# Attention in one kernel: both token halves turned into two banks and normalised together, with the chunks in unused parts of other banks

## The chip, the cores and the metric

The kernel runs on one core of a Trainium2 chip. The metric is device time in microseconds for one execution, median of 3 runs. A core has five engines with a queue each: TensorE (PE; its weight loads are listed as PEld), VectorE (DVE), ScalarE (ACT), GpSimd (POOL) and SyncE (SP), which issues most transfers. They run their own instruction streams in order and wait for each other on semaphores.

## What is computed

64 sequences of 256 tokens (16,384 tokens, width 192) go through one block of a language model: a quantised embedding, an attention in which the score is the distance between queries, and a mixture of 16 experts with a shared one. The attention, the part that matters here:

```
def _l2_dist(Q):
    sq = jnp.sum(Q * Q, axis=-1)
    d2 = sq[..., :, None] + sq[..., None, :] - 2.0 * jnp.einsum('bhnd,bhmd->bhnm', Q, Q)
    d2 = jnp.maximum(d2, 0.0)
    return jnp.where(d2 > 0, jnp.sqrt(jnp.where(d2 > 0, d2, 1.0)), 0.0)
...
qkv = x @ W_qkv.T
...
dist = _l2_dist(Q)
attn = jax.nn.softmax(-dist * scale, axis=-1)
out = jnp.einsum('bhnm,bhmd->bhnd', attn, V)
out = out.transpose(0, 2, 1, 3).reshape(B, N, E)
return out @ W_out.T + b_out
```

with 12 heads of 16. Around it: `h = h + attn(layernorm(h))`, and then the layer norm for the experts.

## The kernel before

The program runs its stages one after another, with a barrier of all engines between them: constants, embedding and projection, `attention`, gate scores, shared expert, the choice of tokens, experts. The change lies in `attention` (L506). It works on one sequence of 256 tokens (two halves of 128, `STEPS` = 2) at a time in a software pipeline that is written out by hand: every engine has a `step(i)`, called for i = 0 to 72, in which calls stand in the order in which the engine runs them. Four ages of sequences are in one step: `i` (distances), `v` = i - 7 (values), `r` = i - 8 (normalisation), `p` = i - 9 (projection and residual). A call does nothing if its sequence is not between 0 and 63, so steps 64 to 72 have no distances.

- TensorE: `fill(i, f)`, f = 0 to 8, writes a bank of scores `d_ps[f % 3]`; `turn(v, g)` transposes the one block of exponentials that symmetry left out, into `t_ps`; `values(v, g)` multiplies by the values into `o_ps`; `turn_out(r, s)` transposes half s of the output so that tokens lie on partitions, into `x_ps`; `turn_pack(p)` transposes the split output back into `c_ps`; `project(p)` multiplies it by the output weights, again into `x_ps`.
- VectorE: `clamp(i, f)` moves each score bank to SBUF (L811), `keep_turned` (L818) copies `t_ps`, `normalise(r, s)` takes the reciprocal of the row sums (L824) and multiplies (L828), `keep_chunks(p)` copies `c_ps` (L836), `add_rows(p)` adds the residual and takes statistics (L845, L850), `aggregate(p)` finishes these (L857).
- ScalarE: `keep_out(r)` copies `o_ps` to `o_sb` (L903), then two bulk passes over 128x4608 elements: square roots (L894) in two steps, exponentials (L897) in the next two, with a table load at each turn.
- POOL: `add_bias`, `split_out(r)` (L588 to L591) makes the 16-bit high and low parts of the normalised output, which `turn_pack` waits for as `lo_done`; `norm` is the next layer norm.
- SP loads the stacks, values and rows, and stores the results.

`x_ps` is one bank and serves both halves in turn, so `turn_out(r, 1)` waits until the first half is normalised (`att_done`). PSUM has 8 banks: three `d_ps`, one `t_ps`, two `o_ps` (declared for four groups of 256, of which three are used), one `x_ps`, one `c_ps`. All are in use. Semaphores count up; `need(engine, sem, n)` waits until `sem` has reached n.

Of the kernel before, what the change touches and what calls it, by code (L numbers as in the profile page):

```python
# [21 lines left out]
F32 = mybir.dt.float32  # L22
F16 = mybir.dt.float16
# [3 lines left out]
P = 128  # L27
D = 192
REST = D - P
HEADS = 12  # L30
HD = D // HEADS
SEQ = 256
STEPS = SEQ // P
# [42 lines left out]
def need(eng, sem, value):  # L76

    if value > 0:  # L80
        eng.wait_ge(sem, value)
# [424 lines left out]
def attention(nc, k, dims, w_out, b_out, stack_dram, v_dram, h_dram, h1_dram, pack_dram):  # L506
# [11 lines left out]
    NB, group = dims["NB"], dims["group"]  # L518
# [4 lines left out]
    W = 3 * P  # L523
    FILLS = 3 * HEADS // 4
    with Mem(nc, "att") as m:
# [18 lines left out]
        d_ps = [m.bank(f"d_ps{i}") for i in range(3)]  # L544
        t_ps = m.bank("t_ps")[:].rearrange("p (h n) -> p h n", n=P)
        o_ps = m.ps("o_ps", [P, 4, SEQ], F32)
        x_ps = m.bank("x_ps")
        c_ps = m.bank("c_ps", F16)[:].rearrange("p (c n) -> p c n", n=SEQ)
        (dist_mm, clamped, rooted, exped, turned, e10_done, pv_done, o_done, ot_done, recip_done, att_done,
         hi_done, lo_done, xt_done, chunks_done, wo_done, h1_done, hb_done) = (m.sem(x) for x in (  # L550
             "dist_mm", "clamped", "rooted", "exped", "turned", "e10_done", "pv_done", "o_done", "ot_done",
# [18 lines left out]
        def _(pool):  # L570
# [12 lines left out]

            def split_out(t):
                if t.live(NB):
                    pool.wait_ge(att_done, t.times(2, 2))
                    need(pool, xt_done, t.times(1, 0))
                    nc.gpsimd.tensor_copy(pack[:, :, 0:D], att[:]).then_inc(hi_done, 1)  # L588
                    pool.wait_ge(hi_done, t.times(1, 1))
                    nc.gpsimd.tensor_tensor(pack[:, :, D:2 * P], att[:, :, P:D], pack[:, :, P:D], ALU.subtract)  # L590
                    nc.gpsimd.tensor_tensor(pack[:, :, 2 * P:PACK], att[:, :, 0:P], pack[:, :, 0:P],  # L591
                                            ALU.subtract).then_inc(lo_done, 1)
# [94 lines left out]
        def _(pe):  # L687
# [49 lines left out]
                                     start=False, stop=True, skip_group_check=True)  # L737
                last.then_inc(pv_done, 1)

            def turn_out(r, s):  # L740
                if r.live(NB):
                    if s == 0:
                        pe.wait_ge(o_done, r.times(1, 1))
                        need(pe, h1_done, r.times(1, 0))
                    else:
                        pe.wait_ge(att_done, r.times(2, 1))
                    for g in range(3):
                        last = pe.transpose(x_ps[:, g * P:(g + 1) * P], o_sb[:, g, s * P:(s + 1) * P], k["eye32"][:])
                    last.then_inc(ot_done, 1)

            def turn_pack(r):
                if r.live(NB):
                    pe.wait_ge(lo_done, r.times(1, 1))
                    need(pe, chunks_done, r.times(1, 0))
                    for s in range(STEPS):
                        for c in range(3):
                            last = pe.transpose(c_ps[:, c, s * P:(s + 1) * P], pack[:, s, c * P:(c + 1) * P], k["eye16"][:])
                    last.then_inc(xt_done, 1)

            def project(r):  # L760
                if r.live(NB):
                    pe.wait_ge(chunks_done, r.times(1, 1))
                    pe.wait_ge(att_done, r.times(2, 2))
                    for s in range(STEPS):
                        for c, (w, x) in enumerate(CHUNKS):
                            last = pe.matmul(x_ps[:, s * D:(s + 1) * D], chunks[:, x, s * P:(s + 1) * P], w_out[:, w, :],
                                             start=c == 0, stop=c == len(CHUNKS) - 1)
                    last.then_inc(wo_done, 1)

            def step(i):  # L770
                v, r, p = i.back(lag), i.back(out), i.back(post)
                fill(i, 0)
                fill(i, 1)
                turn(v, 0)
                fill(i, 2)
                turn_pack(p)
                fill(i, 3)
                turn(v, 1)
                values(v, 0)
                fill(i, 4)  # L780
                project(p)
                fill(i, 5)
                turn(v, 2)
                values(v, 1)
                fill(i, 6)
                turn_out(r, 0)
                fill(i, 7)
                values(v, 2)
                turn_out(r, 1)
                fill(i, 8)  # L790

            run_steps(NB, 0, post, step)
# [2 lines left out]
        def _(dve):  # L795
# [21 lines left out]
                    need(dve, pv_done, v.times(3, g - 1))  # L817
                    nc.vector.tensor_copy(e10[:, (v.slot(2) + g) % 2], t_ps).then_inc(e10_done, 1)  # L818

            def normalise(r, s):  # L820
                if r.live(NB):
                    dve.wait_ge(ot_done, r.times(2, s + 1))
                    heads = x_ps[:, 0:W].rearrange("p (h d) -> p h d", d=32)
                    nc.vector.reciprocal(recip[:, s, :], heads[:, :, HD]).then_inc(recip_done, 1)  # L824
                    dve.wait_ge(recip_done, r.times(2, s + 1))
                    if s == 0:
                        need(dve, lo_done, r.times(1, 0))
                    nc.vector.tensor_tensor(att[:, s, :].rearrange("p (h d) -> p h d", d=HD), heads[:, :, 0:HD],  # L828
                                            recip[:, s, :, None].to_broadcast([P, HEADS, HD]),
                                            ALU.mult).then_inc(att_done, 1)  # L830

            def keep_chunks(r):
                if r.live(NB):
                    dve.wait_ge(xt_done, r.times(1, 1))
                    need(dve, wo_done, r.times(1, 0))
                    nc.vector.tensor_copy(chunks[:], c_ps[:, 0:3, :]).then_inc(chunks_done, 1)  # L836

            def add_rows(r):
                if r.live(NB):
                    a = r.slot(2)  # L840
                    dve.wait_ge(wo_done, r.times(1, 1))
                    dve.wait_ge(hb_done, r.times(1, 1))
                    need(dve, h1_out[a], r.use(2, 16, 0))
                    need(dve, xn_done, r.times(1, -1))
                    nc.vector.scalar_tensor_tensor(out=h1[:, a], in0=x_ps[:, 0:STEPS * D].rearrange("p (s d) -> p s d", d=D),  # L845
                                                   scalar=inv, in1=hb[:, a], op0=ALU.mult, op1=ALU.add).then_inc(h1_done, 1)
                    dve.wait_ge(h1_done, r.times(1, 1))
                    need(dve, aggr_done, r.times(1, 0))
                    for s in range(STEPS):
                        last = nc.vector.bn_stats(stats[:, s, :], h1[:, a, s, :])  # L850
                    last.then_inc(stat_done, 1)
# [8 lines left out]
            def step(i):  # L860
# [10 lines left out]
                keep_turned(v, 2)  # L871
                add_rows(p)
                clamp(i, 6)
                normalise(r, 0)
                aggregate(p)
                clamp(i, 7)
                normalise(r, 1)
                clamp(i, 8)

            run_steps(NB, 0, post, step)  # L880
# [2 lines left out]
        def _(act):  # L883
# [15 lines left out]
            def keep_out(v):  # L899
                if v.live(NB):  # L900
                    act.wait_ge(pv_done, v.times(3, 3))
                    need(act, ot_done, v.times(2, 0))
                    nc.scalar.copy(o_sb[:], o_ps[:, 0:3, :]).then_inc(o_done, 1)  # L903

            def step(i):
# [892 lines left out]
```

## Time and profile before

| | |
|---|---|
| median of 3 runs | 2781.57 us (2781.57 to 2786.21) |
| the profiled execution | 2784.72 us, span 2783.0 us |
| busy: PE, DVE, ACT, POOL | 91%, 72%, 56%, 48% of the span |
| busy in 500 to 900 us (attention): PE, DVE, ACT, POOL | 357.4, 385.4, 362.4, 272.1 of 400 us |

All instruction rows come from the one profiled execution. A row in order of time gives start and duration in us, the engine, the line, what is written and read, how many instructions are merged in the row, and in brackets how long the engine was idle before it and what ended that. Recorded durations on one engine can overlap a little, so the cost of an instruction on its engine is better read from start to start.

### The profile page before, as it was taken

The page shows a single profiled execution, that of the slowest core. Times are in us where ns is not written, and L with a number is a line of the kernel's source. Part 1 is how long each engine was busy: PE and PEld are TensorE (multiplying, and loading weights), DVE is VectorE, ACT ScalarE, POOL GpSimd, SP SyncE. Part 2 cuts the span into 40 slices and gives each one's busy share as a digit, 9 for nine tenths or more (in the row PEclk, how much of TensorE's full clock was granted, in tenths as well). Part 3 has the DMA queues.
Part 4 walks back from the last instruction along what each step waited for, and adds up shares of the span by engine and source line. Part 5 has one row for each costly group of instructions (what it writes and reads, how often), then busy time and mean ns, then how long its engine had stood idle before and what let it go on. Part 6 is the DMA issues. An engine that isn't in the chain of part 4 may idle for free. (4 is left out here: it accounts for less than half of the span.)

```text
span 2783.0 us, 61058 instructions
## 1 busy us (share of the span) xinstructions
PE 2527.3 (91%) x23384; PEld 1637.3 (59%) x23384; DVE 1991.4 (72%) x4430; ACT 1558.6 (56%) x2043; POOL 1324.5 (48%) x1557
## 2 busy tenths in 40 slices
PE   5898688888888858999948999999999999999997
PEld 3555266666666547666625666666666666666664
DVE  6888699999999735888845666666666665666653
ACT  5787488998999913333323444444444444444443
POOL 6787146666666750000004454554545454554453
PEclk9999699999999979999968999999999999999998
DMA  5666566766666335222233333333334343343222
GB/s 146 196 205 198 119 143 158 155 161 161 155 155 164 106 98 171 83 84 83 84 86 74 73 73 75 70 56 59 74 72 73 74 73 63 51 76 69 41 43 23
DMA packets 245186, 286.62 MB, mean 103 GB/s; under 512 B 45344, under 2 KB 217760, under 8 KB 244896
## 3 DMA queue, kind: packets, MB, share of 16 engines
q1 hardware_dynamic: 189600, 217.67, 29.3%
q0 software_dynamic: 55296, 65.05, 14.5%
q8 instruction: 186, 3.05, 0.5%
q14 instruction: 104, 0.85, 0.1%
HBM read 179.32 MB, written 103.28 MB: 102 GB/s over the span
## 5 line engine op out<-in xcount | busy, mean ns | idle before, releaser
L1557 POOL DMA_INDIRECT out<-experts_y,experts_ids x256 | 403.9, 1578 | 410.7 <-DVE experts_y L1656 352.1
L998 ACT CAST experts_h_hi<-experts_h_ps 128x512 f16<-128x512 f32 x384 | 225.1, 586 | 509.9 <-DVE experts_h_ps L1008 509.9
L962 PE MATMUL experts_g_ps<-experts_chunks,experts_wgu 128*128 128x512 f16 x1920 | 478.1, 380 | 1.6 <-ACT experts_chunks L987 1.6
L962 PE MATMUL experts_u_ps<-experts_chunks,experts_wgu 128*128 128x512 f16 x1920 | 478.3, 380 | 0.0
L1008 DVE SCALAR_TENSOR_TENSOR experts_h_ps<-experts_u_ps,experts_silu 128x512 f32<-128x512 f32 x384 | 268.1, 698 | 268.4 <-PE experts_u_ps L962 251.7
L977 PE MATMUL experts_y_ps<-experts_wd,experts_h_hi 128*128 128x192 f16 x3072 | 411.9, 246 | 2.6 <-DVE experts_h_lo L1016 1.2
L1016 DVE TENSOR_TENSOR experts_h_lo<-experts_h_ps,experts_h_hi 128x512 f16<-128x512 f32 x384 | 265.0, 690 | 205.0 <-ACT experts_h_hi L998 205.0
L811 DVE TENSOR_SCALAR att_dist<-att_d_ps 128x512 f32<-128x512 f32 x576 | 376.7, 679 | 27.1 <-PE att_d_ps L704 15.2
L977 PE MATMUL experts_y_ps<-experts_wd,experts_h_lo 128*128 128x192 f16 x1536 | 377.9, 246 | 0.0
L1544 POOL DMA_INDIRECT experts_rows<-packs,experts_ids x256 | 250.0, 976 | 265.7 <-DVE experts_ids L1640 112.8
L977 PEld LDWEIGHTS experts_y_ps<-experts_wd,experts_h_hi 128*128 128x128 f16 x3072 | 276.5, 98 | 107.1 <-DVE experts_h_lo L1016 38.4
L995 ACT ACTIVATE experts_silu<-experts_g_ps 128x512 f32<-128x512 f32 x384 | 230.1, 599 | 180.0 <-PE experts_g_ps L962 178.1
L962 PEld LDWEIGHTS experts_u_ps<-experts_chunks,experts_wgu 128*128 128x128 f16 x1920 | 186.9, 98 | 231.2 <-DVE experts_h_ps L1008 7.7
L894 ACT ACTIVATE att_dist<-att_dist 128x4608 f32<-128x4608 f32 x64 | 255.6, 4040 | 32.2 <-DVE att_dist L811 32.0
L962 PEld LDWEIGHTS experts_g_ps<-experts_chunks,experts_wgu 128*128 128x128 f16 x1920 | 180.9, 98 | 145.9 <-issue 3.2
L897 ACT ACTIVATE att_dist<-att_dist 128x4608 f32<-128x4608 f32 x64 | 255.3, 4040 | 0.2
L1330 POOL MEMSET choose_less<- 128x128 f16 x1 | 0.2, 206 | 384.3 <-POOLq L99 384.3
L699 PE MATMUL att_d_ps<-att_moving,att_fixed 128*128 128x256 f16 x768 | 145.7, 288 | 28.3 <-DMA att_fixed<-stack 26.5
L977 PEld LDWEIGHTS experts_y_ps<-experts_wd,experts_h_lo 128*128 128x128 f16 x1536 | 150.3, 98 | 0.0
L260 POOL DMA_INDIRECT emb_row<-in_emb,emb_picked x128 | 130.0, 1016 | 36.9 <-issue 19.6
L818 DVE COPY att_e<-att_t_ps 128x512 f32<-128x512 f32 x192 | 130.9, 682 | 17.1 <-PE att_t_ps L714 17.1
L606 POOL TENSOR_SCALAR att_work<-att_h,att_mv,att_rstd 128x192 f32<-128x192 f32 x128 | 128.8, 1015 | 6.7
(211 smaller groups left out, 4752.4 us busy)
## 6 DMA issues: line engine op xcount, KB each, us to landing
att_moving<-stack SPq DMA_DIRECT2D x128, 192.0 KB
att_fixed<-stack SPq DMA_DIRECT2D x256, 96.0 KB
values<-emb_vals SPq DMA_DIRECT2D x64, 204.0 KB
att_vals<-values SPq DMA_DIRECT2D x64, 204.0 KB
h<-emb_h SPq DMA_DIRECT2D x64, 192.0 KB
att_hb<-h SPq DMA_DIRECT2D x64, 192.0 KB, 2.5
h<-att_h SPq DMA_DIRECT2D x64, 192.0 KB, 2.7
packs<-att_xpack SPq DMA_DIRECT2D x64, 192.0 KB, 3.0
```

The costliest lines, as they stand in the source:

```text
L699: last = pe.matmul(d_ps[kind][:, j * SEQ:(j + 1) * SEQ], fixed[:, a, h, 0:P], moving[:, a, h, :], start=True, stop=True)
L811: nc.vector.tensor_scalar(into, d_ps[kind][:].rearrange("p (h n) -> p h n", n=SEQ if kind < 2 else P), 0.0, None, ALU.min).then_inc(clampe ...
L894: nc.scalar.activation(whole, whole, ACT.Sqrt, scale=-2.0).then_inc(rooted, 1)
L897: nc.scalar.activation(whole, whole, ACT.Exp, scale=-float(HD) ** -0.5).then_inc(exped, 1)
L962: last = pe.matmul(ps[:], w[:, s, f * P:(f + 1) * P], chunks[:, x, :], start=c == 0, stop=c == len(CHUNKS) - 1)
L977: last = pe.matmul(self.y_tile(t), h[:, f % 3, cols], wd[:, f, part, :], start=f == 0 and c == 0 and t % 2 == 0, stop=f == self.nf - 1 and ...
L995: self.nc.scalar.activation(self.silu[:, s], self.g_ps[:], ACT.Silu, scale=1.0 / SPLIT).then_inc(self.silu_done, 1)
L998: self.nc.scalar.copy(self.h_hi[:, f % 3], self.h_ps[:]).then_inc(self.hi_done, 1)
L1008: self.nc.vector.scalar_tensor_tensor(out=self.h_ps[:], in0=self.u_ps[:], scalar=1.0 / SPLIT, in1=self.silu[:, s], op0=ALU.mult, op1=ALU.m ...
L1016: self.nc.vector.tensor_tensor(self.h_lo[:, f % 3], self.h_ps[:], self.h_hi[:, f % 3], ALU.subtract).then_inc(self.lo_done, 1)
L1544: nc.gpsimd.indirect_dma_start(out=rows[:, a, s, :], out_offset=None, in_=pack_dram, in_offset=bass.IndirectOffsetOnAxis(ap=ids[:, t.slot( ...
L1557: nc.gpsimd.indirect_dma_start(out=out_dram, in_=y[:, a, s, :], in_offset=None, compute_op=ALU.add, out_offset=bass.IndirectOffsetOnAxis(a ...
```

## The change

`x_ps` becomes two banks, one for each half of the tokens. `turn_out(r)` transposes both halves at once, `normalise(r)` handles both with one reciprocal and one multiply, placed after `clamp(i, 7)`, and `aggregate` follows it. The bank for this is that of `c_ps`: the chunks now lie in the unused fourth group of `o_ps` (two of them) and in the unused last 128 words of the first bank of `x_ps` (one). `keep_chunks` becomes two copies, and `turn_pack`, which now writes into a bank that `keep_out` reads, waits for `o_done` of the sequence after its own.

```diff
-        x_ps = m.bank("x_ps")
-        c_ps = m.bank("c_ps", F16)[:].rearrange("p (c n) -> p c n", n=SEQ)
+        x_ps = m.ps("x_ps", [P, STEPS, 512], F32)
+        c_ps = [o_ps[:, 3, 0:P].bitcast(F16), o_ps[:, 3, P:SEQ].bitcast(F16), x_ps[:, 0, W:512].bitcast(F16)]
...
-                    pool.wait_ge(att_done, t.times(2, 2))
+                    pool.wait_ge(att_done, t.times(1, 1))
...
-            def turn_out(r, s):
+            def turn_out(r):
                 if r.live(NB):
-                    if s == 0:
-                        pe.wait_ge(o_done, r.times(1, 1))
-                        need(pe, h1_done, r.times(1, 0))
-                    else:
-                        pe.wait_ge(att_done, r.times(2, 1))
-                    for g in range(3):
-                        last = pe.transpose(x_ps[:, g * P:(g + 1) * P], o_sb[:, g, s * P:(s + 1) * P], k["eye32"][:])
+                    pe.wait_ge(o_done, r.times(1, 1))
+                    need(pe, h1_done, r.times(1, 0))
+                    for s in range(STEPS):
+                        for g in range(3):
+                            last = pe.transpose(x_ps[:, s, g * P:(g + 1) * P], o_sb[:, g, s * P:(s + 1) * P], k["eye32"][:])
                     last.then_inc(ot_done, 1)
...
                     pe.wait_ge(lo_done, r.times(1, 1))
-                    need(pe, chunks_done, r.times(1, 0))
+                    need(pe, chunks_done, r.times(2, 0))
+                    need(pe, o_done, min(r.c + 2, NB))
                     for s in range(STEPS):
                         for c in range(3):
-                            last = pe.transpose(c_ps[:, c, s * P:(s + 1) * P], pack[:, s, c * P:(c + 1) * P], k["eye16"][:])
+                            last = pe.transpose(c_ps[c][:, s * P:(s + 1) * P], pack[:, s, c * P:(c + 1) * P], k["eye16"][:])
...
-            def normalise(r, s):
+            def normalise(r):
                 if r.live(NB):
-                    dve.wait_ge(ot_done, r.times(2, s + 1))
-                    heads = x_ps[:, 0:W].rearrange("p (h d) -> p h d", d=32)
-                    nc.vector.reciprocal(recip[:, s, :], heads[:, :, HD]).then_inc(recip_done, 1)
-                    dve.wait_ge(recip_done, r.times(2, s + 1))
-                    if s == 0:
-                        need(dve, lo_done, r.times(1, 0))
-                    nc.vector.tensor_tensor(att[:, s, :].rearrange("p (h d) -> p h d", d=HD), heads[:, :, 0:HD],
-                                            recip[:, s, :, None].to_broadcast([P, HEADS, HD]),
+                    dve.wait_ge(ot_done, r.times(1, 1))
+                    heads = x_ps[:, :, 0:W].rearrange("p s (h d) -> p s h d", d=32)
+                    nc.vector.reciprocal(recip[:], heads[:, :, :, HD]).then_inc(recip_done, 1)
+                    dve.wait_ge(recip_done, r.times(1, 1))
+                    need(dve, lo_done, r.times(1, 0))
+                    nc.vector.tensor_tensor(att[:].rearrange("p s (h d) -> p s h d", d=HD), heads[:, :, :, 0:HD],
+                                            recip[:, :, :, None].to_broadcast([P, STEPS, HEADS, HD]),
                                             ALU.mult).then_inc(att_done, 1)
...
-                    nc.vector.tensor_copy(chunks[:], c_ps[:, 0:3, :]).then_inc(chunks_done, 1)
+                    nc.vector.tensor_copy(chunks[:, 0:2], o_ps[:, 3].bitcast(F16).rearrange("p (c n) -> p c n", n=SEQ)
+                                          ).then_inc(chunks_done, 1)
+                    nc.vector.tensor_copy(chunks[:, 2], c_ps[2]).then_inc(chunks_done, 1)
...
-                    need(act, ot_done, v.times(2, 0))
+                    need(act, ot_done, v.times(1, 0))
```

VectorE, from `add_rows` to the first clamp of the next step, before (`att_x_ps` is the bank of the turned output, `att_d_ps` that of the scores):

```order
L845 SCALAR_TENSOR_TENSOR att_h<-att_x_ps,att_hb 128x384
L850 BN_STATS att_stats<-att_h 128x6 x2
L811 TENSOR_SCALAR att_dist<-att_d_ps 128x2x256
L824 RECIPROCAL att_recip<-att_x_ps 128x12
L828 TENSOR_TENSOR att_att<-att_x_ps,att_recip 128x192
L857 BN_AGGR att_mv<-att_stats 128x2 x2
L811 TENSOR_SCALAR att_dist<-att_d_ps 128x2x256
L824 RECIPROCAL att_recip<-att_x_ps 128x12
L828 TENSOR_TENSOR att_att<-att_x_ps,att_recip 128x192
L811 TENSOR_SCALAR att_dist<-att_d_ps 128x4x128
L811 TENSOR_SCALAR att_dist<-att_d_ps 128x2x256 x2
```

The same place on VectorE after, and on to the copies of the chunks:

```order
L844 SCALAR_TENSOR_TENSOR att_h<-att_x_ps,att_hb 128x384
L849 BN_STATS att_stats<-att_h 128x6 x2
L809 TENSOR_SCALAR att_dist<-att_d_ps 128x2x256 x2
L822 RECIPROCAL att_recip<-att_x_ps 128x24
L825 TENSOR_TENSOR att_att<-att_x_ps,att_recip 128x384
L856 BN_AGGR att_mv<-att_stats 128x2 x2
L809 TENSOR_SCALAR att_dist<-att_d_ps 128x4x128
L809 TENSOR_SCALAR att_dist<-att_d_ps 128x2x256 x2
L816 COPY att_e<-att_t_ps 128x512
L809 TENSOR_SCALAR att_dist<-att_d_ps 128x4x128
L833 COPY att_chunks<-att_o_ps 128x512
L835 COPY att_chunks<-att_x_ps 128x256
```

The clamps 6 and 7 now stand side by side, one pair of instructions does the work of two, and the aggregate has moved behind it.

TensorE, from fill 6 to fill 8, before:

```order
L699 MATMUL att_d_ps<-att_moving,att_fixed 128x256 x2
L748 MATMUL att_x_ps<-top_eye,att_o_sb 128x128 x3
L699 MATMUL att_d_ps<-att_moving,att_fixed 128x256 x2
L728 MATMUL att_o_ps<-att_dist,att_vals 32x256 x4
L732 MATMUL att_o_ps<-att_e,att_vals 32x128 x4
L736 MATMUL att_o_ps<-att_dist,att_vals 32x128 x4
L748 MATMUL att_x_ps<-top_eye,att_o_sb 128x128 x3
L704 MATMUL att_d_ps<-att_moving,att_fixed 128x128 x4
```

The same on TensorE after:

```order
L699 MATMUL att_d_ps<-att_moving,att_fixed 128x256 x2
L746 MATMUL att_x_ps<-top_eye,att_o_sb 128x128 x6
L699 MATMUL att_d_ps<-att_moving,att_fixed 128x256 x2
L728 MATMUL att_o_ps<-att_dist,att_vals 32x256 x4
L732 MATMUL att_o_ps<-att_e,att_vals 32x128 x4
L736 MATMUL att_o_ps<-att_dist,att_vals 32x128 x4
L704 MATMUL att_d_ps<-att_moving,att_fixed 128x128 x4
```

All six transposes of the output now stand ahead of fill 7, and none is left ahead of fill 8.

## Rows read from the trace of the kernel before

**Rows 1.** Table by stretches; columns: stretch, length, busy time (count) per engine, clock, DMA share, GB/s
```profile
500.00:900.00 400.00, 357.41 (x5046) 255.18 (x5034) 385.36 (x855) 362.40 (x137) 272.10 (x426) 1.00 0.66 158
...
980.00:1032.00 52.00, 31.01 (x346) 21.16 (x344) 19.23 (x54) 2.40 (x3) 36.54 (x57) 0.70 0.20 66
```

**Rows 2.** One steady step in order of time: start, duration, instruction, idle before
```profile
702.40 1.88 DVE L811 TENSOR_SCALAR att_dist<-att_d_ps 128x512 f32<-128x512 f32 x3
...
704.25 0.51 PE L757 MATMUL att_c_ps<-top_eye,att_pack 128*128 128x128 f16 x6 [0.72 <-POOL att_pack L591]
...
704.92 0.42 PEld L714 LDWEIGHTS att_t_ps<-top_eye,att_dist 128*128 128x128 f32 x4 [0.23 <-DVE att_e L818]
...
707.58 0.39 PE L704 MATMUL att_d_ps<-att_moving,att_fixed 128*128 128x128 f16 x4
...
708.00 0.69 DVE L811 TENSOR_SCALAR att_dist<-att_d_ps 128x512 f32<-128x512 f32 x1 [0.27 <-PE att_d_ps L704]
...
709.90 0.52 PE L748 MATMUL att_x_ps<-top_eye,att_o_sb 128*128 128x128 f32 x3 [0.16 <-DVE att_h L845]
...
710.26 0.38 PE L699 MATMUL att_d_ps<-att_moving,att_fixed 128*128 128x256 f16 x2
710.32 0.68 DVE L811 TENSOR_SCALAR att_dist<-att_d_ps 128x512 f32<-128x512 f32 x1
...
710.91 0.22 DVE L824 RECIPROCAL att_recip<-att_x_ps 128x12 f32<-128x12 f32 x1
...
711.17 0.36 DVE L828 TENSOR_TENSOR att_att<-att_x_ps,att_recip 128x192 f32<-128x192 f32 x1
...
711.45 0.24 DVE L857 BATCH_NORM_AGGREGATE att_mv<-att_stats 128x2 f32<-128x6 f32 x2
711.58 0.31 PEld L748 LDWEIGHTS att_x_ps<-top_eye,att_o_sb 128*128 128x128 f32 x3 [0.21 <-DVE att_att L828]
...
711.60 0.66 DVE L811 TENSOR_SCALAR att_dist<-att_d_ps 128x512 f32<-128x512 f32 x1
...
711.97 0.39 PE L704 MATMUL att_d_ps<-att_moving,att_fixed 128*128 128x128 f16 x4
...
712.18 0.23 DVE L824 RECIPROCAL att_recip<-att_x_ps 128x12 f32<-128x12 f32 x1
...
712.22 0.80 ACT L903 COPY att_o_sb<-att_o_ps 128x768 f32<-128x768 f32 x1 [1.64 <-PE att_x_ps L748]
...
712.44 0.36 DVE L828 TENSOR_TENSOR att_att<-att_x_ps,att_recip 128x192 f32<-128x192 f32 x1
...
712.71 1.88 DVE L811 TENSOR_SCALAR att_dist<-att_d_ps 128x512 f32<-128x512 f32 x3
```

**Rows 3.** Groups by line and shape, VectorE, 500 to 900 us
```profile
L845 DVE SCALAR_TENSOR_TENSOR att_h<-att_x_ps,att_hb 128x384 f32<-128x384 f32 x39 | 21.4, 549 | 0.0
L836 DVE COPY att_chunks<-att_c_ps 128x768 f16<-128x768 f16 x38 | 20.8, 548 | 0.0
```

**Rows 4.** ScalarE in order of time, from 939 us
```profile
939.19 0.80 ACT L903 COPY att_o_sb<-att_o_ps 128x768 f32<-128x768 f32 x1 [1.64 <-PE att_x_ps L748]
...
949.19 0.78 ACT L903 COPY att_o_sb<-att_o_ps 128x768 f32<-128x768 f32 x1
...
957.75 0.78 ACT L903 COPY att_o_sb<-att_o_ps 128x768 f32<-128x768 f32 x1
...
968.02 0.80 ACT L903 COPY att_o_sb<-att_o_ps 128x768 f32<-128x768 f32 x1 [0.19 <-PE att_x_ps L748]
```

**Rows 5.** A tail step in order of time
```profile
979.44 0.51 PE L757 MATMUL att_c_ps<-top_eye,att_pack 128*128 128x128 f16 x6 [1.99 <-POOL att_pack L591]
...
985.68 0.52 PE L748 MATMUL att_x_ps<-top_eye,att_o_sb 128*128 128x128 f32 x3 [0.33 <-DVE att_h L845]
...
987.72 0.23 DVE L824 RECIPROCAL att_recip<-att_x_ps 128x12 f32<-128x12 f32 x1 [0.71 <-PE att_x_ps L748]
...
987.99 0.36 DVE L828 TENSOR_TENSOR att_att<-att_x_ps,att_recip 128x192 f32<-128x192 f32 x1
```

More of the change, by code:

```diff
@@ L761, in project @@
                 if r.live(NB):
-                    pe.wait_ge(chunks_done, r.times(1, 1))
-                    pe.wait_ge(att_done, r.times(2, 2))
+                    pe.wait_ge(chunks_done, r.times(2, 2))
+                    pe.wait_ge(att_done, r.times(1, 1))
                     for s in range(STEPS):
                         for c, (w, x) in enumerate(CHUNKS):
-                            last = pe.matmul(x_ps[:, s * D:(s + 1) * D], chunks[:, x, s * P:(s + 1) * P], w_out[:, w, :],
+                            last = pe.matmul(x_ps[:, s, 0:D], chunks[:, x, s * P:(s + 1) * P], w_out[:, w, :],
                                              start=c == 0, stop=c == len(CHUNKS) - 1)
@@ L785, in step @@
                 fill(i, 6)
-                turn_out(r, 0)
+                turn_out(r)
                 fill(i, 7)
                 values(v, 2)
-                turn_out(r, 1)
                 fill(i, 8)
@@ L844, in add_rows @@
                     need(dve, xn_done, r.times(1, -1))
-                    nc.vector.scalar_tensor_tensor(out=h1[:, a], in0=x_ps[:, 0:STEPS * D].rearrange("p (s d) -> p s d", d=D),
+                    nc.vector.scalar_tensor_tensor(out=h1[:, a], in0=x_ps[:, :, 0:D],
                                                    scalar=inv, in1=hb[:, a], op0=ALU.mult, op1=ALU.add).then_inc(h1_done, 1)
@@ L873, in step @@
                 clamp(i, 6)
-                normalise(r, 0)
+                clamp(i, 7)
+                normalise(r)
                 aggregate(p)
-                clamp(i, 7)
-                normalise(r, 1)
                 clamp(i, 8)
```

## The prediction

> **What bounds the kernel now.** I read the head of the page first, then a table by stretches, then the instructions of one repeated step in order of time. At the head of the page TensorE has the largest busy share, but that is an average over stages, and the change touches the attention stage alone (about 296 to 1031 us of the span). In that stage's steady part VectorE is busy 385.4 of 400 us, ScalarE 362.4, TensorE 357.4, and the granted clock of TensorE is 1.00 [rows 1]. So VectorE is the candidate; the order of time shows how tight it is. One step lasts 712.71 - 702.40 = 10.31 us [rows 2]. In it VectorE waits visibly only once, 0.27 us ahead of `clamp(i, 5)`, for TensorE's `fill(i, 5)`. What stands behind it closes the loop that sets the step: VectorE does clamp 8, clamp 0, clamp 1 and `keep_turned(v, 0)`; TensorE then runs without a pause from `turn(v, 1)` (704.92) to `fill(i, 5)` (707.58 + 0.39); then VectorE again, `clamp(i, 5)`, `keep_turned(v, 2)`, `add_rows`, `clamp(i, 6)`, both normalisations, `clamp(i, 8)`. What VectorE does between 704.9 and 708.0 has 0.27 us to spare; what it does from 708.00 on is paid in full. ScalarE, by contrast, sat idle 1.64 us ahead of `keep_out` in this step [rows 2].
>
> **Normalising once instead of twice (on the path).** Before, from the start of `clamp(i, 6)` to the start of `clamp(i, 8)` is 712.71 - 710.32 = 2.39 us. By the starts in [rows 2] this is: clamp 6 0.59, reciprocal 0.26, multiply 0.28, aggregate 0.15, clamp 7 0.58, reciprocal 0.26, multiply 0.27. After, the same work is clamp 6, clamp 7, one reciprocal of 24 elements, one multiply of 384, aggregate. The price of an element read from PSUM: a clamp of 512 takes 0.68 us, `add_rows` on 384 takes 0.549 [rows 2, 3], so 0.13 us for 128, about 1.02 ns each. The reciprocal becomes 0.26 + 12 x 1.02 ns = 0.27, the multiply 0.27 + 192 x 1.02 ns = 0.47 from start to start. So without any wait: 0.59 + 0.58 + 0.27 + 0.47 + 0.15 = 2.06 us, 0.33 less.
>
> **The other half of the same edit: `fill(i, 7)` comes later.** The three transposes of the second half now stand ahead of `fill(i, 7)` in TensorE's queue. Three such transposes took 0.36 us from the first one's start to the next instruction (709.90 to 710.26) and 0.39 at the other place (711.58 to 711.97). I take 0.38. Fill 7 then ends at 710.64 + 0.38 = 711.02; VectorE starts a clamp about 0.03 after the fill's end (707.97 to 708.00), so at 711.05, where `clamp(i, 7)` could start at 710.32 + 0.59 = 710.91. A new wait of 0.14 us. The path is 2.20 us and the step gains **0.19 us**. Fill 8 starts 0.38 - 0.21 = 0.17 us later than before at most (the second turn's wait for the first normalisation, 0.21 in [rows 2], is gone) and would end near 712.5; the new clamp 8 starts at 710.32 + 2.20 = 712.52, so it is just covered.
>
> The page VectorE: DVE Perf Modes of the Trainium skill, in its section on the TRN2 errata, gives an instruction that reads PSUM a fixed 120 cycles of 0.96 GHz plus one per element (an estimate of 0.125 us saved for each merged instruction, 0.25 in all against my 0.33). By that page the step would gain 0.11 us and the steady part 6 us; the row of the multiply of 192 (0.358 us, where the page's form gives 0.325) lies above it, so I keep the rows.
>
> **Chunks in three places.** `keep_chunks` was one copy of 768 two-byte elements, 0.548 us [rows 3]. The next instruction starts some 0.08 us ahead of a recorded end (710.32 + 0.68 against 710.91), so that is 0.47 from start to start. With a fixed part of 0.549 - 384 x 1.02 ns = 0.16 us, an element cost 0.51 ns. Copies of 512 and 256 then take 0.42 and 0.29, and from start to start 0.08 less each, 0.55 in sum: 0.08 more. It lies in the stretch with 0.27 to spare, so it costs nothing in a steady step; without that cover 0.08. Bounds: nothing at all below; above, both copies at the four-byte rate, 512 x 1.02 + 256 x 1.02 ns + 2 x 0.08 = 0.94, 0.47 more than now, of which 0.20 stick out. I take the lower price because the row of the old copy shows the fast rate for the same type and contiguous elements.
>
> **The new wait in `turn_pack`.** It waits for ScalarE's `keep_out` of the same step, since the chunks now share a bank with the third group of `o_ps`. Behind it on TensorE stand fill 3, `turn(v, 1)`, `values(v, 0)`, fill 4, and all of the loop above; VectorE waits for those. `keep_out` starts at 712.22 and takes 0.80, so it ends at 713.02, while `turn_pack` is ready about 1.85 us after clamp 8 starts (702.40 to 704.25), at 714.56. 1.5 us of cover. ScalarE itself needs 968.02 - 0.19 - 957.75 = 10.08 us for a step with a table load and 957.75 - 949.19 = 8.56 for one without [rows 4], in turn; the new step of 10.12 us holds both. Cost zero.
>
> **POOL.** `split_out` starts after the last multiply as before; TensorE waited 0.72 us for its `lo_done` at `turn_pack` (704.25). That wait is not what ends last: VectorE's e10 copy, after clamp 8, clamp 0 and clamp 1, lets `turn(v, 1)` go at 704.92, and its weight load waited 0.23 us for that copy. Now the aggregate stands between multiply and clamp 8 on VectorE, so POOL gets 0.15 us of lead more. `aggregate` moves back by about 0.9 us, but POOL reads it only after the split, over 2 us later. No DMA is issued by a moved step, and SP's waits (`pv_done`, `h1_done`, `dist_mm`) keep their order. Zero.
>
> **How often.** The fills run in steps 0 to 63, the turned outputs in 8 to 71: 56 steps have both, 56 x 0.19 = 10.6 us.
>
> **The tail.** In the last eight steps, without fills, the chain runs multiply, POOL's split, `turn_pack`, `project`, `add_rows`, `turn_out`, normalise. Before, the second reciprocal starts at 987.72 after a wait of 0.71 and the multiply ends at 987.99 + 0.36 = 988.35; the first transposes start at 985.68 [rows 5]. After, six transposes end about 0.52 + 0.38 = 0.90 later, at 986.58, the reciprocal follows at 986.62, the multiply at 986.89 and ends at 987.45: 0.90 us a step. In the first four tail steps ScalarE is still at its bulk work, and `turn_pack` must now wait for its `keep_out`. Its own chain from 939.19 on is 10.0 + 8.56 + 10.08 + 8.56 us (the starts at 949.19 and 957.75 had no idle ahead of them [rows 4]), so the fifth `keep_out` starts at 976.4 and ends at 977.2, and the `turn_pack` behind it cannot be sooner; four times 0.90 would put it at 979.44 - 3.6 = 975.8 [rows 5]. So these steps give 2.2 us. Four more steps give 3.6, and the split copies, uncovered in the last two, cost 0.2: together about 5.5 us, between 2 and 8, because TensorE ran part of this stretch at its lower level, 1.2 GHz (granted clock 0.70 from 980 to 1032 [rows 1]).
>
> **Sum.** 10.6 + 5.5 = 16.1 us. The profiled execution took 2784.72 us, 3.15 above the median of the runs; from it 2768.6, from the median of 2781.57 us **2765.5 us**, which I give.
>
> **Rivals.** (1) Fill 7 is not late: if transposes to a fresh bank let the fill slip in sooner, the gain is the full 0.33 a step, 18.5 + 5.5: 2757.6 us. Against it are both distances of 0.36 and 0.39. (2) The copies lose the fast rate: 0.20 a step sticks out and eats the 0.19; the tail is left: about 2777 us, no difference. Against it is the row of the old copy. (3) **Slower**: the three added transposes hold fill 7 back not by the distance between them (0.12) but by their own recorded duration, 0.27 each (three overlapping ones are recorded as 0.52 us at 709.90: two distances of 0.12 and one duration of about 0.27). Fill 7 then ends at 710.64 + 0.82 = 711.46 and clamp 7 starts at 711.49, 0.58 late where 0.33 is gained: 0.25 us more a step, 14 us, less about 3 of tail, since the transposes eat there too: 2792 us. It decides from 0.19 us a transpose on, where the wait eats the whole 0.33. Against it is that the next fill started 0.36 after the first of three. The page TensorE: Matmul & The Clock Gate of the Trainium skill, in its part on the PE-mode transpose, gives about 275 ns for one; the rows agree with 0.273 as a duration, but not as a distance. (4) The new wait binds in the steady part too: it must make `keep_out` end 1.5 us later than above. Then ScalarE's 9.3 us on average (10.08 and 8.56 in turn) is still under the step, so a single late one is made up: at worst the steady gain halves, 2771 us.
>
> **How the numbers follow.** What a measurement can tell from no change is about 0.2%, 5.6 us: faster ends at 2776, slower begins at 2787.1. Forecast 2765.5 with its neighbours and (4), 0.62 + 0.06; rival (1) 0.10; rival (2), or a loop that I did not see that takes the steady gain, 0.14; rival (3) or another price of two-bank reads 0.08. One in a hundred of the forecast's own cases falls within 0.2% too. The range reaches from rival (1) to just beyond rival (2), 2757 to 2778. Faster 0.77, same 0.15, slower 0.08.
>
> **What would show it.** A step near 10.12 us; `clamp(i, 7)` with a wait of about 0.14 us for L699; a reciprocal near 0.24 us and a multiply near 0.55; two copies of 0.42 and 0.29; the wait ahead of clamp 5 shrunk to about 0.19; no wait of TensorE for L903's line in steady steps, one in the tail. It is wrong if clamp 7 waits over 0.3 us, if the multiply on two banks takes over 0.7, or if a wait for `keep_out` shows at `turn_pack` between 400 and 900 us.

## The result, and the profile after

| | before | after |
|---|---|---|
| median of 4 runs each | 2781.57 us (2779.64 to 2786.21) | 2763.97 us (2761.30 to 2766.82) |
| the profiled execution | 2784.72 us, span 2783.0 | 2761.30 us, span 2759.3 |

The ratio is 0.9936, with a 95% interval of 0.992 to 0.9952: faster by 0.64%, 17.6 us, where 16.1 was forecast, and the time lies inside the predicted range. The two profiled executions are 23.7 us of span apart, though. Cut at three events, they show where (the third is VectorE's first instruction that adds up the output of the shared expert, L1231 before and L1229 after):

| us | start to the first `keep_out` | to TensorE's first instruction of the gate stage | to the first output of the shared expert | to the end |
|---|---|---|---|---|
| before | 362.8 | 673.7 | 69.7 | 1676.8 |
| after | 363.3 | 655.1 | 64.8 | 1676.1 |

The attention part gives 18.6 us. The part behind it, the gate stage and the start of the shared expert, which the change doesn't touch, shows 4.9 less. Over all the profiled executions (table behind the experiments) it lies between 66.3 and 69.7 us with the attention in one bank, and between 64.8 and 69.4 with the two banks. So 18.6 is what the change has to explain, and I take 4.9 for the difference of two executions.

The table by stretches, first line as in [rows 1] (stretch, length, busy time and count of PE, PEld, DVE, ACT and POOL, granted clock, DMA share, GB/s), then four tail steps, each from one `keep_out` to the next, of after:

```profile
500.00:900.00 400.00, 363.14 (x5137) 257.89 (x5136) 388.96 (x828) 368.85 (x139) 275.35 (x432) 1.00 0.68 160
...
958.70:967.81 9.11, 7.86 (x103) 5.72 (x104) 3.99 (x11) 8.66 (x4) 4.68 (x8) 0.81 0.12 35
967.81:976.02 8.21, 6.78 (x107) 4.88 (x108) 4.71 (x13) 0.80 (x2) 7.00 (x12) 1.00 0.31 94
976.02:984.23 8.21, 6.77 (x107) 4.88 (x107) 4.71 (x13) 0.80 (x2) 7.00 (x12) 1.00 0.33 101
984.23:992.43 8.20, 6.70 (x106) 4.74 (x105) 4.70 (x13) 0.79 (x1) 6.98 (x12) 1.00 0.22 68
```

VectorE is still the busiest in the steady part, 389.0 of 400 us. The steady step, in order of time, of after (it answers to [rows 2]):

```profile
697.26 1.85 DVE L809 TENSOR_SCALAR att_dist<-att_d_ps 128x512 f32<-128x512 f32 x3
...
702.84 0.69 DVE L809 TENSOR_SCALAR att_dist<-att_d_ps 128x512 f32<-128x512 f32 x1 [0.21 <-PE att_d_ps L704]
...
704.74 0.85 PE L746 MATMUL att_x_ps<-top_eye,att_o_sb 128*128 128x128 f32 x6 [0.16 <-DVE att_h L844]
...
705.16 1.37 DVE L809 TENSOR_SCALAR att_dist<-att_d_ps 128x512 f32<-128x512 f32 x2
...
705.42 0.38 PE L699 MATMUL att_d_ps<-att_moving,att_fixed 128*128 128x256 f16 x2
...
706.45 0.30 DVE L822 RECIPROCAL att_recip<-att_x_ps 128x24 f32<-128x24 f32 x1
...
706.78 0.56 DVE L825 TENSOR_TENSOR att_att<-att_x_ps,att_recip 128x384 f32<-128x384 f32 x1
...
706.88 0.80 ACT L901 COPY att_o_sb<-att_o_ps 128x768 f32<-128x768 f32 x1 [1.47 <-PE att_o_ps L736]
...
707.25 0.24 DVE L856 BATCH_NORM_AGGREGATE att_mv<-att_stats 128x2 f32<-128x6 f32 x2
...
707.41 1.85 DVE L809 TENSOR_SCALAR att_dist<-att_d_ps 128x512 f32<-128x512 f32 x3
...
709.10 0.28 PE L756 MATMUL att_o_ps<-top_eye,att_pack 128*128 128x128 f16 x2 [0.57 <-POOL att_pack L591]
```

Clamp 8 of the step ahead starts at 697.26, so the step lasts 707.41 - 697.26 = 10.15 us. Over 22 steps, from `keep_out` to `keep_out`, it is 10.149 (706.88 to 930.16), against 10.317 before (712.22 to 939.19 [rows 2, 4]): 0.168 less, times 56 steps 9.4 us. From clamp 6 to clamp 8 it is now 707.41 - 705.16 = 2.25 us, where it was 2.39: clamps 6 and 7 take 1.29 to the reciprocal's start, against 0.59 + 0.58 = 1.17 without a wait, so clamp 7 waited 0.12 for fill 7; then the reciprocal 0.33 from start to start, the multiply 0.47, the aggregate 0.16. The six transposes of `turn_out` hold fill 7 for 705.42 - 704.74 = 0.68 us. `turn_pack` (709.10) waits for POOL as it did, and not for `keep_out`.

The groups of VectorE by line and shape, 500 to 880 us, of after (they answer to [rows 3]):

```profile
L825 DVE TENSOR_TENSOR att_att<-att_x_ps,att_recip 128x384 f32<-128x384 f32 x38 | 21.2, 558 | 1.3
...
L833 DVE COPY att_chunks<-att_o_ps 128x512 f16<-128x512 f16 x37 | 15.3, 412 | 0.0
L822 DVE RECIPROCAL att_recip<-att_x_ps 128x24 f32<-128x24 f32 x38 | 11.3, 297 | 0.0
L835 DVE COPY att_chunks<-att_x_ps 128x256 f16<-128x256 f16 x37 | 10.3, 278 | 0.0
```

In the tail, from the last steady `keep_out` (930.16; before 939.19 [rows 4]) to the gate stage, after needs 88.2 us and before 97.3: 9.1 less. ScalarE in order of time, of after, beside [rows 4]:

```profile
930.16 0.80 ACT L901 COPY att_o_sb<-att_o_ps 128x768 f32<-128x768 f32 x1 [1.47 <-PE att_o_ps L736]
940.16 0.78 ACT L901 COPY att_o_sb<-att_o_ps 128x768 f32<-128x768 f32 x1
948.72 0.78 ACT L901 COPY att_o_sb<-att_o_ps 128x768 f32<-128x768 f32 x1
958.70 0.78 ACT L901 COPY att_o_sb<-att_o_ps 128x768 f32<-128x768 f32 x1
967.81 0.80 ACT L901 COPY att_o_sb<-att_o_ps 128x768 f32<-128x768 f32 x1 [0.46 <-PE att_o_ps L736]
976.02 0.80 ACT L901 COPY att_o_sb<-att_o_ps 128x768 f32<-128x768 f32 x1 [7.41 <-PE att_o_ps L736]
```

The three starts from 940.16 to 958.70 have no idle ahead of them: ScalarE's bulk passes set the steps that end there. The start at 967.81 waited 0.46 us for TensorE. The table by stretches of the tail of before, from `keep_out` to `keep_out`:

```profile
957.75:968.02 10.27, 7.98 (x105) 5.65 (x106) 4.62 (x13) 10.05 (x6) 7.03 (x11) 0.83 0.26 76
968.02:977.11 9.09, 6.77 (x109) 4.88 (x107) 4.86 (x14) 8.68 (x3) 7.02 (x11) 1.00 0.29 91
977.11:987.78 10.67, 8.35 (x109) 5.88 (x108) 4.87 (x14) 0.80 (x2) 7.02 (x11) 0.84 0.24 72
987.78:998.43 10.65, 8.33 (x109) 5.74 (x107) 4.96 (x14) 0.80 (x1) 7.02 (x11) 0.84 0.25 82
998.43:1009.10 10.67, 8.26 (x106) 5.47 (x103) 4.96 (x14) 0.80 (x2) 7.02 (x11) 0.84 0.17 49
```

The first four steps take 37.92 us before (939.19 to 977.11) and 37.65 after (930.16 to 967.81), the next three 31.99 and 24.62. In these three TensorE did the same kind of work at a granted clock of 0.84 before and 1.00 after. The one step of before at 1.00 that ScalarE did not set (968.02 to 977.11) took 9.09 us. So the shorter chain is 9.09 - 8.21 = 0.88 us a step, and the rest of 10.67 - 8.21, 1.58 us, goes with the clock.

### The profile page after: what moved, and what is told of

Read it like the earlier page. It is cut to its first block and busy times, and to the rows that moved or that the text cites. A ratio compares the mean times of both kernels' runs of the same rounds, so it can differ in the third digit from the quotient of the medians.

```text
span 2759.3 us, 60995 instructions
## 1 busy us (share of the span) xinstructions
PE 2516.9 (91%) x23384; PEld 1629.6 (59%) x23384; DVE 1984.1 (72%) x4366; ACT 1557.7 (56%) x2043; POOL 1322.2 (48%) x1557
```

## The experiments

What the page of the profile can't tell apart is: whether the 0.168 us is the merged pair of instructions less the wait for fill 7, whether the two added costs (wait, second copy) are as hidden as they look, and what the clock did for the tail.

**The changed kernel again, unaltered.**

> The changed kernel once more, unaltered, as the measure for the others. Theory A (the steady steps give 0.17 us each, 56 times, and the tail gives the rest, whose size hangs on TensorE's granted clock there): the steady step is 10.15 us again, while the tail (from the first bulk-free keep_out to the gate stage) may differ by some us from the first profile. Theory B (the tail's clock is part of the change's effect): the three bulk-free tail steps are 8.21 us again at a granted clock of 1.00. Time about 2764 us.

Measured: 2764.12 us, ratio 0.9941 (0.9927 to 0.9954). The step is 10.15 us again, the three late tail steps 8.21, 8.21 and 8.20 us, the attention part 655.5. The result and both of its parts repeat.

**Fill 7 ahead of the transposes.**

```diff
                 fill(i, 6)
-                turn_out(r)
                 fill(i, 7)
+                turn_out(r)
```

> The changed kernel, but TensorE does fill 7 ahead of the six transposes. Theory A: VectorE's clamp 7 waited 0.12 us for fill 7 (from clamp 6 to the reciprocal 1.29 us, of which two clamps make 1.17); that wait goes, the steady step falls from 10.15 to about 10.03, 56 x 0.12 = 6.7 us less, about 2757 us. Rival: the 0.12 us are something else (the reciprocal reading two banks starts late), or the transposes now come later and the reciprocal waits for them: step 10.15 or more, no gain.

Measured: 2754.59 us, ratio 0.9906 (0.9891 to 0.9921), which lies wholly below the interval of the changed kernel run beside it (from 0.9927 on). In order of time, of this kernel:

```profile
697.61 0.84 PE L746 MATMUL att_x_ps<-top_eye,att_o_sb 128*128 128x128 f32 x6
...
698.03 1.27 DVE L809 TENSOR_SCALAR att_dist<-att_d_ps 128x512 f32<-128x512 f32 x2
...
699.22 0.30 DVE L822 RECIPROCAL att_recip<-att_x_ps 128x24 f32<-128x24 f32 x1
...
700.18 1.26 DVE L809 TENSOR_SCALAR att_dist<-att_d_ps 128x512 f32<-128x512 f32 x2
```

Clamps 6 and 7 now take 1.19 us instead of 1.29: the wait for fill 7 is gone. The transposes start with no idle ahead of them, since fill 7 fills the 0.16 us in which they waited for `add_rows`. The step is 10.05 us and the attention part 649.7, 5.8 less than in the kernel above, where 6.7 was expected. The medians are 9.5 apart; the 3.7 beyond that I put down to the spread of executions. The wait was real, and one exchanged pair of calls takes it away. Of all kernels that ran, this has the lowest median.

**The changed banks and order, but two halves in `normalise`.** The new banks, the order of `turn_out` and the wait stay; the reciprocal and the multiply are split again, in a row.

```diff
-                    nc.vector.reciprocal(recip[:], heads[:, :, :, HD]).then_inc(recip_done, 1)
...
+                    for s in range(STEPS):
+                        heads = x_ps[:, s, 0:W].rearrange("p (h d) -> p h d", d=32)
+                        nc.vector.reciprocal(recip[:, s, :], heads[:, :, HD]).then_inc(recip_done, 1)
+                        dve.wait_ge(recip_done, r.times(2, s + 1))
...
```

> The changed kernel with its banks and its order, but the normalisation as two reciprocals of 12 and two multiplies of 192 in a row instead of one of each. Theory A (the gain is the fixed cost of two fewer instructions on VectorE): 2 x (0.26 + 0.27) = 1.06 us in place of 0.33 + 0.47 = 0.80, 0.26 more a step, 56 times, and about 2 us in the tail: about 2780 us, back to the time of before. Rival (the gain is the round trip between VectorE and TensorE that fell away, whatever the number of instructions): within 3 us of the changed kernel, about 2765.

Measured: 2778.29 us, ratio 0.9985 (0.9975 to 0.9996). VectorE in order of time, of this kernel:

```profile
690.40 1.37 DVE L809 TENSOR_SCALAR att_dist<-att_d_ps 128x512 f32<-128x512 f32 x2
691.68 0.22 DVE L824 RECIPROCAL att_recip<-att_x_ps 128x12 f32<-128x12 f32 x1
691.94 0.36 DVE L826 TENSOR_TENSOR att_att<-att_x_ps,att_recip 128x192 f32<-128x192 f32 x1
692.21 0.22 DVE L824 RECIPROCAL att_recip<-att_x_ps 128x12 f32<-128x12 f32 x1
692.47 0.36 DVE L826 TENSOR_TENSOR att_att<-att_x_ps,att_recip 128x192 f32<-128x192 f32 x1
692.75 0.24 DVE L857 BATCH_NORM_AGGREGATE att_mv<-att_stats 128x2 f32<-128x6 f32 x2
692.90 1.85 DVE L809 TENSOR_SCALAR att_dist<-att_d_ps 128x512 f32<-128x512 f32 x3
...
700.81 1.36 DVE L809 TENSOR_SCALAR att_dist<-att_d_ps 128x512 f32<-128x512 f32 x2
```

Reciprocals and multiplies take 692.75 - 691.68 = 1.07 us, where the merged pair takes 707.25 - 706.45 = 0.80. The step is 10.41 us (690.40 to 700.81): 0.26 more than with the merge, 0.10 more than before. So merging is worth 0.26 us, not 0.33, and the new order without the merge loses 56 x 0.10 = 5.6 us in the steady part. The kernel is still 4 us faster than before: its tail takes 88.6 us against 97.3, with late steps of 8.46 and 8.47 us at a granted clock of 1.00. So nearly the whole gain of the tail comes without the merge: a late step goes from 9.09 to 8.46 us at the same clock as the transposes of the second half no longer stand behind `values(v, 2)`, and the merge adds the 0.25 down to 8.21. In the step of [rows 5] they start 987.14 - 985.68 = 1.46 us behind those of the first half (TensorE, before):

```profile
987.14 0.55 PE L748 MATMUL att_x_ps<-top_eye,att_o_sb 128*128 128x128 f32 x3
```

**The new wait alone, on the kernel before.**

```diff
...
                     need(pe, chunks_done, r.times(1, 0))
+                    need(pe, o_done, min(r.c + 2, NB))
```

> The kernel before with the added wait alone: turn_pack waits for keep_out of the next sequence. Theory A (there is 1.5 us of cover in a steady step, and in the tail of before keep_out ends 0.6 us or more ahead of turn_pack): no difference, 2781 us within 2. Rival (the wait costs something each step, which the change hides in its gain): 0.05 us or more a step, 2784 us or more.

Measured: 2783.22 us, ratio 1.0005 (0.9996 to 1.0015). Between 500 and 880 us `turn_pack` waits for POOL alone, as before. The attention part is 675.2 us, 1.5 more than before, all of it in the tail (98.8 us). The wait is free in the steady part. The 1.5 is not its doing either: in this tail too `turn_pack` waits for POOL alone, and the kernel of the next experiment, which lacks the wait, has a tail of 98.9. Both have five tail steps at a granted clock of 0.82 to 0.84, where the profiled execution of before has four.

**The second copy of the chunks alone, on the kernel before.**

```diff
-                    nc.vector.tensor_copy(chunks[:], c_ps[:, 0:3, :]).then_inc(chunks_done, 1)
+                    nc.vector.tensor_copy(chunks[:, 0:2], c_ps[:, 0:2, :]).then_inc(chunks_done, 1)
+                    nc.vector.tensor_copy(chunks[:, 2], c_ps[:, 2, :]).then_inc(chunks_done, 1)
...
```

> The kernel before with the copy of the chunks alone in two pieces (512 and 256 two-byte elements). Theory A (0.08 to 0.13 us more on VectorE, inside the 0.27 us that it waits for fill 5 anyway): the wait ahead of clamp 5 shrinks to about 0.2, the step stays 10.31 us, the time within 2 us of before. Rival (each further instruction is paid): 0.06 us or more a step, 3.5 us or more, about 2786 us.

Measured: 2783.86 us, ratio 1.0005 (0.9994 to 1.0016); the step stays at 10.31 us. VectorE's groups, 500 to 880 us, of this kernel:

```profile
L811 DVE TENSOR_SCALAR att_dist<-att_d_ps 128x512 f32<-128x512 f32 x332 | 219.1, 678 | 7.7 <-PE att_d_ps L704 7.7
...
L836 DVE COPY att_chunks<-att_c_ps 128x512 f16<-128x512 f16 x37 | 15.3, 414 | 0.0
L837 DVE COPY att_chunks<-att_c_ps 128x256 f16<-128x256 f16 x37 | 10.4, 280 | 0.0
```

The wait of clamp 5 for fill 5 falls from 0.27 us to 7.7 / 37 = 0.21: the added 0.07 us eats waiting time and nothing else, as in the changed kernel (0.21 at 702.84).

**Idle matmuls in the tail, before and after.** From step 64 on, eight matmuls a step whose results nobody reads stand ahead of `turn_pack`, where TensorE waits for POOL. They change no other work; they give TensorE something to do in its pauses. The edit is the same in both kernels:

```diff
+            def keep_busy(i):
+                if i.c >= NB:
+                    need(pe, clamped, NB * FILLS)
+                    for j in range(8):
+                        pe.matmul(d_ps[j % 3][:, 0:SEQ], fixed[:, 0, j, 0:P], moving[:, 0, j, :], start=True, stop=True)
...
                 fill(i, 2)
+                keep_busy(i)
                 turn_pack(p)
```

On the kernel before:

> The kernel before, with eight idle matmuls (results unused) a step, from step 64 on, in the pause in which TensorE waits for POOL ahead of turn_pack. Theory A (the tail steps of before take 10.66 us instead of 9.09 because TensorE's granted clock falls in each, and what lifts it is TensorE's activity): the granted clock stays at 1.00, the bulk-free steps fall to 9.1 us, three to four times 1.57, some 5 to 7 us less, about 2776 us. Rival (the clock falls for another reason, or its fall is not what makes the steps long): steps of 10.66 us again, no gain or some us more for the added matmuls.

On the changed kernel:

> The changed kernel with the same idle matmuls in its tail. Theory A (its bulk-free tail steps already run at 1.00, 8.21 us each, only one earlier step and the last one are at a lower clock): 1 to 3 us less than the changed kernel, about 2762 us; the advantage over the kernel before with the same matmuls shrinks to about 12 us. Rival (the tail gain has nothing to do with the clock): the distance between the two pairs stays 18 us.

Measured: 2777.52 us, ratio 0.9981 (0.997 to 0.9992), and 2760.99 us, ratio 0.9924 (0.991 to 0.9939). The stretches between the `keep_out`s of the tail, of the kernel before with idle matmuls:

```profile
967.14:975.70 8.56, 7.18 (x112) 5.46 (x113) 4.45 (x13) 8.56 (x5) 6.56 (x11) 1.00 0.23 73
975.70:984.03 8.33, 6.89 (x110) 4.95 (x108) 4.14 (x12) 0.79 (x3) 6.88 (x11) 1.00 0.24 71
984.03:993.11 9.08, 7.64 (x117) 5.63 (x115) 4.86 (x14) 0.80 (x1) 7.00 (x11) 1.00 0.34 96
993.11:1002.20 9.09, 7.65 (x117) 5.60 (x115) 4.87 (x14) 0.80 (x2) 7.00 (x11) 1.00 0.21 66
```

The granted clock is 1.00 in all of them, and the steps of 10.67 us have become 9.08 and 9.09, with the unchanged chain. The tail shrinks from 97.3 to 89.4 us, 7.9 less, with none of the change in it. On the changed kernel the tail goes from 88.2 and 88.7 (two executions) to 87.9: there was next to nothing left to win. In these records the chain itself is worth only 89.4 - 87.9 = 1.5 us of tail. At full clock ScalarE alone sets the first four steps of the kernel before, and its fifth `keep_out` starts 37.09 us behind the first (938.61 to 975.70); TensorE has run ahead by then, and the step from 975.70 takes 8.33 us. In the changed kernel with idle matmuls `turn_pack` waits for `keep_out` three times here, 3.3 us in all, and the fifth starts after 37.65. So at full clock the new wait may cost some tenths of a us in the tail; no run has it alone at that clock.

The medians say this less sharply. The idle matmuls bring the kernel before 4.5 us (2782.0 to 2777.5); the interval of its ratio spans 2.2 to 8.3, which just takes in 7.9. The distance between the two busy kernels is 16.5 us, where the attention parts of their profiled executions differ by 665.7 - 654.8 = 10.9. By the attention parts the forecast of this pair (12) holds; by the medians the rival (18) is nearer, and their intervals leave room for both. That the clock carries a good part of the tail's gain is shown; how much of it, 4.5 us or 7.9, is not settled.

**Both together: fill 7 first, with idle matmuls.**

> The changed kernel with fill 7 ahead of the transposes and the idle matmuls in the tail, both. If the two add up: 2754.6 us less what the idle matmuls gave the changed kernel, about 2752 us. Rival: with steps of 10.05 us ScalarE's table steps (10.08) begin to bind and the sum falls short by some us.

Measured: 2755.79 us, ratio 0.9904 (0.9888 to 0.9919), no different from fill 7 first alone. About 2752 was expected. Its attention part is the shortest of all, 648.9 us, but only 0.8 shorter: with the changed banks the late steps of the tail were at full clock already. The rival, that ScalarE begins to bind, is not what shows: the step is 10.05 us in both.

**Where the reciprocal's price comes from.** On the kernel before, each reciprocal of 12 elements takes the neighbouring column too, so that it works on 24 elements of one bank; the multiply reads the same 12 results as before.

```diff
-                    nc.vector.reciprocal(recip[:, s, :], heads[:, :, HD]).then_inc(recip_done, 1)
+                    nc.vector.reciprocal(recip[:, s], heads[:, :, HD - 1:HD + 1]).then_inc(recip_done, 1)
...
```

> The kernel before, each of its reciprocals over 24 elements (12 row sums and their 12 neighbours) of the one bank, results of the neighbours unused. Theory A (an element of a reciprocal costs 6 ns, six times one of a copy or multiply: 0.226 us for 12, 0.298 for 24): the reciprocal takes 0.30 us as in the changed kernel. Rival (the changed kernel's 0.298 comes from reading two banks): 0.24 us. The whole may be some 8 us longer (0.14 a step) under A, 1 us under the rival.

Measured, one execution of each: 2796.36 us beside 2785.42 for the kernel before; the attention part is 684.2 us, 10.5 more than before. The group of the reciprocal in this kernel:

```profile
L824 DVE RECIPROCAL att_recip<-att_x_ps 128x24 f32<-128x24 f32 x74 | 22.2, 300 | 0.0
```

0.300 us on one bank, 0.297 on two: the number of elements sets it, not the second bank. The reciprocals of 12 elements took 0.225 us in the experiment with two copies, so each of the further twelve costs 0.075 / 12 = 6 ns.

The parts of every profiled execution, cut as in the first table:

| us | to first `keep_out` | attention | gates | to the end | tail in attention |
|---|---|---|---|---|---|
| before | 362.8 | 673.7 | 69.7 | 1676.8 | 97.3 |
| after | 363.3 | 655.1 | 64.8 | 1676.1 | 88.2 |
| after again | 358.7 | 655.5 | 68.2 | 1676.5 | 88.7 |
| fill 7 first | 359.3 | 649.7 | 64.9 | 1676.3 | 88.3 |
| two halves | 360.9 | 669.6 | 67.9 | 1676.2 | 88.6 |
| wait only | 360.2 | 675.2 | 67.2 | 1676.6 | 98.8 |
| two copies only | 361.0 | 675.1 | 67.9 | 1676.2 | 98.9 |
| before, idle matmuls | 362.4 | 665.7 | 68.2 | 1676.7 | 89.4 |
| after, idle matmuls | 361.6 | 654.8 | 65.3 | 1675.9 | 87.9 |
| fill 7, idle matmuls | 365.1 | 648.9 | 69.4 | 1676.2 | 87.5 |
| reciprocal of 24 | 367.6 | 684.2 | 66.3 | 1676.6 | 99.6 |

## Why the prediction came out as it did

- **The bound.** VectorE's loop sets the steady step, and what stands behind clamp 5 is paid in full. Moving 0.10 us on it (fill 7 first) moved the step by 0.10; adding 0.27 us (two halves) moved it by 0.26; adding 0.07 ahead of clamp 5 (two copies) moved nothing. As stated.
- **Normalising once.** Forecast 0.33 us less, measured 0.26. The multiply came out at 0.47 from start to start as worked out. The step that failed is "the reciprocal becomes 0.26 + 12 x 1.02 ns = 0.27": it took the price of an element from clamps and `add_rows`, whereas a reciprocal's element costs 6 ns. It measured 0.33. By the rows the multiply saved 0.08 (0.55 to 0.47) and the reciprocal 0.19 (0.52 to 0.33). The Trainium skill (VectorE: DVE Perf Modes, section on the TRN2 errata) gives an instruction that reads PSUM a fixed 120 cycles, from which I had the estimate of 0.125 us for each merge and 0.25 in all. This trace agrees with its sum and with neither of its parts, so that it came nearer than my own sum is luck.
- **Fill 7 late.** Forecast a wait of 0.14 us, measured 0.12 (0.10 by the kernel without it), since the six transposes take 0.68 us and not the 0.74 of my sum (709.90 to 710.64). Rival (3) asked for 0.27 us between transposes; 0.68 / 6 = 0.11 answers it, while a single one is still recorded as 0.27 or so (0.85 - 5 x 0.115). Rival (1) is excluded by the same rows: the fill did not slip in sooner until it was moved.
- **Step.** 0.168 us where 0.19 was forecast, 9.4 us where 10.6. Of it 0.14 lies between clamp 6 and clamp 8 (2.39 to 2.25), 0.02 between clamp 8 and clamp 5, which no experiment explains.
- **Chunks, wait, POOL.** Copies of 412 and 278 ns (forecast 0.42 and 0.29), no effect alone: rival (2) falls. No wait for `keep_out` in steady steps: rival (4) falls. POOL's order cost nothing.
- **The tail.** Forecast 5.5 us, measured 9.1. This is the term that was mis-sized, in two steps with opposite signs. That `turn_pack` waits for `keep_out` here was right: three times in after, 6.0 us in all, the longest in the first of these rows (TensorE in order of time; the second is the `turn_pack` behind the fifth `keep_out`):

```profile
959.62 0.27 PE L756 MATMUL att_o_ps<-top_eye,att_pack 128*128 128x128 f16 x2 [2.89 <-ACT att_o_sb L901]
...
969.43 0.28 PE L756 MATMUL att_o_ps<-top_eye,att_pack 128*128 128x128 f16 x2 [1.10 <-POOL att_pack L591]
```

"So these steps give 2.2 us" let ScalarE's chain alone place the fifth `keep_out` and the `turn_pack` behind it, 38.0 us behind the last steady `keep_out` (977.2 - 939.19). In after it came at 39.27 (969.43 - 930.16), before at 40.25 (979.44 - 939.19): 0.98 gained. ScalarE's passes took what I had said. But the `turn_pack` that waited for `keep_out` until 959.62 set TensorE going late, at a granted clock of 0.81 (958.70 to 967.81), so that the fifth `keep_out` had to wait for TensorE and started at 37.65 us instead of 37.2, and POOL's split, not `keep_out`, came last ahead of the `turn_pack` behind it. From there on the forecast was 3.4, "four more steps give 3.6" less 0.2 for the copies, and the gain was 8.1. The chain was right (0.88 us a step at equal clock, forecast 0.90), but the step left out that TensorE stays at its upper level, 2.4 GHz, in the shorter steps: the three steps of [rows 5]'s kind went from 10.67 to 8.21 us, 7.37 in sum, and what follows up to the gate stage adds 0.7. I had named the clock as an uncertainty, from a granted 0.70 in [rows 1], and did not carry it through. A late step in after, of the normalisation and the rows around it:

```profile
982.31 0.85 PE L746 MATMUL att_x_ps<-top_eye,att_o_sb 128*128 128x128 f32 x6 [0.33 <-DVE att_h L844]
...
983.19 0.31 DVE L822 RECIPROCAL att_recip<-att_x_ps 128x24 f32<-128x24 f32 x1 [0.38 <-PE att_x_ps L746]
...
983.53 0.56 DVE L825 TENSOR_TENSOR att_att<-att_x_ps,att_recip 128x384 f32<-128x384 f32 x1
...
985.85 0.28 PE L756 MATMUL att_o_ps<-top_eye,att_pack 128*128 128x128 f16 x2 [1.10 <-POOL att_pack L591]
```

From the first transpose to the end of the multiply it is 984.09 - 982.31 = 1.78 us, against 988.35 - 985.68 = 2.67 in [rows 5]: the 0.89 of the chain. TensorE's pause ahead of `turn_pack` is 1.10 us here and was 1.99.

In sum, 16.1 us was forecast as 10.6 + 5.5, and the attention part gained 18.6 = 9.4 + 9.1, up to rounding. That the total came so near was luck in part: the steady gain was 1.2 too large in the forecast and the tail 3.6 too small.

What stays open: which property of TensorE's activity lifts the clock. The late steps of after, with a pause of 1.10 us ahead of `turn_pack`, and those of before with idle matmuls, which leave 1.11 us of that pause, ran at 1.00. Three late steps of before, with a pause of 1.99 us as in [rows 5], ran at 0.84, and the one step of after at 0.81 (958.70) has the pause of 2.89 us of the row above; with idle matmuls there it is 2.01 us, and the step ran at 0.81 again. But the step of before at 968.02 has the same pause of 1.99 us and ran at 1.00, and no run here separates the pause from the rest of what TensorE does.

## What to carry to other kernels

Two instructions on the bounding engine that do the same to two banks are worth merging, but look first at what the merged form needs ahead of it in another engine's queue: here the three transposes that moved ahead of a score fill took back 0.10 to 0.12 of 0.26 us until that fill was put ahead of them. Price each operation from its own rows, two sizes if there are any, and never a reciprocal from a copy. Where a tail in which the engines wait for each other in turn shows a granted clock below 1.00, work out the change at both levels of the clock: here the shorter chain paid 0.88 us a step and the clock 1.58.

## What was not expected of the hardware

Between 12 elements (0.225 us) and 24 (0.300), a reciprocal on VectorE costs 6 ns an element, some six times the 1.02 ns of a clamp or a multiply here. And eight matmuls a step that compute nothing of use made the kernel before 0.19% faster (0.9981, 0.997 to 0.9992); in the profiled execution the late steps ran at a granted clock of 1.00 instead of 0.84.
